# Four edits to a twelve-sublayer cross-attention network on one core: semaphores released a stage later, query norms of four heads in one bank, two more banks in the masked context stages, and weight loads that move into the attention stage

### Which function is being tuned?

```python
# L0_xattn: 16 heads of 128; queries and keys normalised per head
q = rmsnorm((layernorm(x) @ Wq).reshape(B, S, 16, 128), gq)   # x * rsqrt(mean(x*x) + 1e-5) * g
k = rmsnorm((ctx @ Wk).reshape(B, 1601, 16, 128), gk)
out = softmax(q @ k.T / sqrt(128)) @ v ; x = x + out @ Wo
# L1_xattn, L3_xattn: 16 query heads on 8 key heads, no norm, keys hidden by a mask
scores = where(mask, q @ k.T / sqrt(128), -inf) ; out = softmax(scores) @ v
# L0_attn (rotary, 4 groups of 4 heads), L3_attn (16 heads with biases): causal self-attention
# L0_ffn: 32 experts, the best 6 of each token, and two shared experts
```

### What does the change do?

Four things are edited.

1. `stage`, `fetch`, `wide_attention` and `ffn_L0` lose the barrier behind the clears. The clears stay on SP. The semaphores go onto a list (`release_later`) and come free for reuse only when the next block has closed (`release_cleared`), that is behind the barrier of that block.
2. The queries of the first cross-attention get a function of their own, `normalised_queries`. The unscaled query (times the gains) is folded at once and copied into `QT`. The sums of squares of four heads go into one bank, 32 partitions each, by four products with 32 columns of ones. One root and one reciprocal serve four heads. A product with a constant matrix (`c_row_pick`, 256 KB, a new load) spreads a head's row of reciprocals over all partitions, and DVE multiplies `QT` by it in place. The plain `head_queries` of the other cross-attentions keeps its order of work.
3. In the masked context stages `V_BANKS` and `M_BANKS` have two banks each.
4. In `wide_attention` SP issues the first group, the tables and the biases, then comes the layernorm; the other groups, `w_o` and the expert weights are issued by SP within the attention's stage. `w_o` has a semaphore of its own, on which PE waits at `join(0)`.

```diff
@contextmanager
def stage(nc, *names):
...
         with nc.Block() as block:
             yield block, sems
+        release_cleared()
         for s in sems.values():
             nc.sync.sem_clear(s)
-        nc.all_engine_barrier()
+        release_later(ctx)
...
def fetch(nc, *pairs):
...
         nc.sync.sem_clear(arrived)
-        nc.all_engine_barrier()
+        release_later(ctx)
...
+def normalised_queries(nc, M, A, Wq, WkT, g_q, g_k):
...
+                def fold(h):
+                    pe.wait_ge(S["q_ready"], h + 1)
+                    if h >= 2:
+                        pe.wait_ge(S["kept"], h - 1)
+                    nc.tensor.matmul(M.bank[4 + h % 2], wkT[:, h, :], q[:, h % 2, :], start=True, stop=True).then_inc(S["folded"], 1)
+
+                def sum_squares(b):
+                    pe.wait_ge(S["squared"], 4 * b + 4)
+                    if b >= 2:
+                        pe.wait_ge(S["rooted"], b - 1)
+                    for j in range(4):
+                        last = nc.tensor.matmul(M.bank[2 + b % 2][32 * j:32 * j + 32, :], M.ones[:, 0:32],
+                                                sq[:, (4 * b + j) % 8, :], start=True, stop=True)
+                    last.then_inc(S["summed"], 1)
+
+                def spread(h):
+                    pe.wait_ge(S["inverted"], h // 4 + 1)
+                    if h >= 2:
+                        pe.wait_ge(S["scaled"], h - 1)
+                    nc.tensor.matmul(M.bank[6 + h % 2], pick[:, h % 4, :], root[:, h // 4 % 2, :], start=True,
+                                     stop=True).then_inc(S["spread"], 1)
...
+                for n in range(HEADS + 7):
+                    if n < HEADS:
+                        project(n)
+                    if n % 4 == 0 and 1 <= n // 4 <= BATCHES:
+                        sum_squares(n // 4 - 1)
+                    if 1 <= n <= HEADS:
+                        fold(n - 1)
+                    if n >= 7:
+                        spread(n - 7)
...
-    V_BANK, T_BANK, M_BANK, X_BANK = 3, 4, 5, 6
+    V_BANKS, M_BANKS = ((3, 7), (5, 6)) if kind == "mask" else ((3,), (5,))
...
-                        if g >= 1:
-                            pe.wait_ge(S["shifted"], NT * g)
+                        if g >= len(M_BANKS):
+                            pe.wait_ge(S["shifted"], NT * (g + 1 - len(M_BANKS)))
...
+        load_group(0)
...
         layernorm(nc, M)
...
+            @block.sync
+            def _(sp):
+                load_group(1)
+                sp.dma_start(wo[:, :, :], wo_src).then_inc(S["wo_in"], 16)
+                for g in range(2, GROUPS):
+                    load_group(g)
+                if then:
+                    then()
+                sp.wait_ge(S["wo_in"], 16)
...
                 def join(u):
                     g, t = divmod(u, 4)
                     pe.wait_ge(S["o_copied"], u + 1)
+                    if u == 0:
+                        pe.wait_ge(S["wo_in"], 16)
```

More of the change, by code:

```diff
@@ L32, in unique, with release_later, release_cleared @@
     return f"{name}_{SERIAL[0]}"
+HELD, BLOCKS = [], [0]
+def release_later(ctx):
+    HELD.append((BLOCKS[0], ctx.pop_all()))
+def release_cleared():
+    BLOCKS[0] += 1
+    while HELD and HELD[0][0] < BLOCKS[0]:
+        HELD.pop(0)[1].close()
 @contextmanager
@@ new lines, in normalised_queries, with sb @@
+def normalised_queries(nc, M, A, Wq, WkT, g_q, g_k):
+    BATCHES = HEADS // 4
+    with ExitStack() as ctx:
+        def sb(name, shape):
+            return ctx.enter_context(nc.sbuf_tensor(unique(name), shape, F32))
+        wq, wkT, pick = sb("wq_sb", [P, KD, HEADS * HD]), sb("wkT_sb", [P, HEADS, CDIM]), sb("row_pick", [P, 4, P])
+        g, q, sq, root = sb("gain", [P, 4]), sb("q_head", [P, 2, TOK]), sb("q_square", [P, 8, TOK]), sb("q_root", [P, 2, TOK])
+        fetched = ctx.enter_context(fetch(
+            nc, (wq[:, :, :], Wq.rearrange("(k p) f -> p k f", p=P)), (wkT[:, :, :], WkT), (pick[:, :, :], A["c_row_pick"]),
+            (g[:, 0:1], g_q.rearrange("(p o) -> p o", o=1)), (g[:, 1:2], g_k.rearrange("(p o) -> p o", o=1))))
+        layernorm(nc, M)
+        with stage(nc, "step", "projected", "q_ready", "squared", "summed", "rooted", "inverted", "folded", "kept", "spread",
+                   "scaled") as (block, S):
@@ L163, in project @@
                                                 start=k == 0, stop=k == KD - 1)
[L164 to L169, removed]
+                    last.then_inc(S["projected"], 1)
                 def fold(h):
-                    pe.wait_ge(S["qn_ready"] if norm else S["q_read"], h + 1)
+                    pe.wait_ge(S["q_ready"], h + 1)
@@ L187, in _ @@
             @block.scalar
             def _(act):
[L189 to L203, removed]
+                for n in range(HEADS + 2):
+                    if n < HEADS:
+                        act.wait_ge(S["projected"], n + 1)
+                        if n >= 8:
+                            act.wait_ge(S["summed"], n // 4 - 1)
+                        nc.scalar.square(sq[:, n % 8, :], M.bank[n % 2]).then_inc(S["squared"], 1)
+                    if n % 4 == 0 and 1 <= n // 4 <= BATCHES:
+                        b = n // 4 - 1
+                        act.wait_ge(S["summed"], b + 1)
+                        if b >= 2:
+                            act.wait_ge(S["spread"], 4 * (b - 1))
+                        nc.scalar.activation(root[:, b % 2, :], M.bank[2 + b % 2], ACT.Sqrt, bias=M.eps[:, 0:1],
+                                             scale=1.0 / HD).then_inc(S["rooted"], 1)
+                    if 1 <= n <= HEADS:
+                        act.wait_ge(S["folded"], n)
+                        nc.scalar.copy(M.QT[:, :, n - 1, :], M.bank[4 + (n - 1) % 2].rearrange(
+                            "p (b q) -> p b q", b=BATCH)).then_inc(S["kept"], 1)
@@ L208, in _ @@
                 fetched(dve)
[L209 to L228, removed]
@@ new lines, in _ @@
+                step(nc.vector.tensor_tensor(g[:, 2:3], g[:, 0:1], g[:, 1:2], ALU.mult))
+                for n in range(HEADS + 7):
+                    if n < HEADS:
+                        dve.wait_ge(S["squared"], n + 1)
+                        if n >= 2:
+                            dve.wait_ge(S["folded"], n - 1)
+                        nc.vector.tensor_scalar(q[:, n % 2, :], M.bank[n % 2], g[:, 2:3], None, ALU.mult).then_inc(S["q_ready"], 1)
+                    if n % 4 == 1 and 1 <= n // 4 <= BATCHES:
+                        b = n // 4 - 1
+                        dve.wait_ge(S["rooted"], b + 1)
+                        nc.vector.reciprocal(root[:, b % 2, :], root[:, b % 2, :]).then_inc(S["inverted"], 1)
+                    if n >= 7:
+                        h = n - 7
+                        x = M.QT[:, :, h, :]
+                        dve.wait_ge(S["spread"], h + 1)
+                        dve.wait_ge(S["kept"], h + 1)
+                        nc.vector.tensor_tensor(x, x, M.bank[6 + h % 2].rearrange("p (b q) -> p b q", b=BATCH),
+                                                ALU.mult).then_inc(S["scaled"], 1)
@@ L1385, in wide_attention @@
             nc.sync.sem_clear(sem)
-        nc.all_engine_barrier()
+        release_later(semaphores)
 def attention_L0(nc, M, A, then=None):
@@ L1818, with __init__ @@
     E, F = 32, 96
-    def __init__(self, nc, A, ctx):
+    def __init__(self, nc, A, ctx, semaphores):
         E, F = self.E, self.F
@@ L2265, in constants @@
          "c_replace": np.where(same & later, -1.0e5 * HD ** 0.5, np.where(same, 0.0, NEG)).astype(f32)}
+    pick = np.zeros((P, 4, P), f32)
+    for j in range(4):
+        pick[32 * j, j, :] = 1.0
+    C["c_row_pick"] = pick
     C["c_pair_heads"] = (row[:, None] // SEQ == np.arange(32)[None, :] // 16).astype(f32)
```

126 lines of the change are left out of this document (70 added, 56 removed).

### What does the profiler show before the change?

One profiled execution on the slowest core, in us unless ns is written; L12 is line 12 of the kernel. 1 busy time (PEld: TensorE's weight loads), 2 busy tenths in 40 slices (PEclk: granted clock), 3 DMA queues, 4 the chain that ended last, 5 costly groups with the idle time before them and its releaser, 6 DMA issues. The chain is left out here.

```text
span 3848.4 us, 36893 instructions
## 1 busy us (share of the span) xinstructions
PE 3043.1 (79%) x10814; PEld 1539.6 (40%) x10814; DVE 2425.6 (63%) x3834; ACT 1675.8 (44%) x3333; POOL 1085.5 (28%) x940
## 2 busy tenths in 40 slices
PE   6799999998498979999802368888835689998696
PEld 2344444444265634444501223333324334444363
DVE  7588888885065527777295547777753357775145
ACT  3355555553142226666201146666611146664241
POOL 0013333335000005666200006565610035665000
PEclk9899999999698989999855579999966899999898
DMA  1200000000600020110001010000000111100301
GB/s 39 87 1 18 18 18 18 18 10 1 172 1 1 1 90 27 35 35 10 11 6 51 18 34 9 18 10 1 1 30 11 39 71 35 35 27 1 101 1 39
DMA packets 73351, 110.38 MB, mean 29 GB/s; under 512 B 15776, under 2 KB 61760, under 8 KB 71744
## 3 DMA queue, kind: packets, MB, share of 16 engines
q1 hardware_dynamic: 73152, 108.03, 8.7%
HBM read 106.96 MB, written 1.05 MB: 28 GB/s over the span
## 5 line engine op out<-in xcount | busy, mean ns | idle before, releaser
L695 POOL TENSOR_TENSOR acc<-acc,probs 128x512 f32<-128x512 f32 (+2 forms) x768 | 981.3, 1278 | 803.0 <-ACT probs L514 779.5
L395 PE MATMUL psum<-QT,ctxT 128*128 128x512 f32 (+1 forms) x1248 | 638.9, 598 | 30.8 <-DMA ctxT<-in_ctx_T 28.2
L412 PE MATMUL psum<-probs,ctx_rows 128*128 128x512 f32 (+1 forms) x1248 | 638.9, 598 | 17.1 <-ACT QT L507 6.4
L595 DVE TENSOR_TENSOR probs<-probs,psum 128x512 f32<-128x512 f32 (+2 forms) x832 | 558.6, 676 | 40.8 <-PE psum L436 40.8
L533 ACT COPY probs<-psum 128x512 f32<-128x512 f32 (+2 forms) x624 | 363.8, 583 | 299.5 <-PE psum L395 296.0
L349 PE MATMUL psum<-wk_sb,ctxT 128*128 128x512 f32 (+1 forms) x832 | 391.8, 599 | 29.0 <-DMA ctxT<-in_ctx_T 17.3
L618 DVE SCALAR_TENSOR_TENSOR top<-psum,hidden,top 128x512 f32<-128x512 f32 (+1 forms) x384 | 287.6, 749 | 157.2 <-ACT probs L533 154.9
L692 POOL COPY acc<-probs 128x512 f32<-128x512 f32 x64 | 45.4, 709 | 1165.2 <-ACT probs L514 1165.2
L412 PEld LDWEIGHTS psum<-probs,ctx_rows 128*128 128x128 f32 (+1 forms) x1248 | 233.0, 191 | 325.7 <-issue 274.2
L468 ACT ACTIVATE ksq<-psum 128x1024 f32<-128x1024 f32 (+1 forms) x208 | 212.5, 1022 | 304.5 <-PE psum L349 301.3
L514 ACT ACTIVATE probs<-probs,hidden 128x512 f32<-128x512 f32 (+1 forms) x416 | 299.3, 724 | 59.0 <-DVE probs L595 58.8
(11 more groups left out here) (410 smaller groups left out, 4006.9 us busy)
## 6 DMA issues: line engine op xcount, KB each, us to landing
ctx_rows<-in_ctx_rows SPq DMA_DIRECT2D x24, 832.0 KB, 4.4
ctxT<-in_ctx_T SPq DMA_DIRECT2D x24, 800.5 KB, 5.2
ctxT<-in_ctx_T SPq DMA_DIRECT2D x8, 792.5 KB, 4.3
wq_sb<-in_L_xattn_Wq SPq DMA_DIRECT2D x3, 2048.0 KB, 7.8
wo_sb<-in_L_xattn_Wo SPq DMA_DIRECT2D x3, 2048.0 KB, 9.7
wd<-in_L_ffn_wd SPq DMA_DIRECT2D x1, 3072.0 KB, 11.9
w_q<-in_L_attn_w_aq SPq DMA_DIRECT2D x8, 256.0 KB, 3.5
w_o<-in_L_attn_w_ao SPq DMA_DIRECT2D x1, 2048.0 KB, 10.5
```

The source lines that it names most:

```text
L395: nc.tensor.matmul(M.bank[i % BANKS][0:m, :], key, M.QT[:, s, HG * (g % U):HG * (g % U + 1), :], start=True, stop=True).then_inc(S["scored ...
L412: last = nc.tensor.matmul(M.bank[V_BANK], rows[0:m, s % 2, t, :], probs[0:m, j % RING, :], start=t == 0, stop=t == NT - 1)
L595: nc.vector.tensor_tensor(x, x, M.bank[M_BANK][0:m, :], ALU.subtract).then_inc(S["shifted"], 1)
L695: nc.gpsimd.tensor_tensor(a, a, x, ALU.add).then_inc(S["summed"], 1)
```

### How long did it take before?

| | us |
|---|---|
| median of three runs | 3847.69 (3847.55 to 3851.03) |
| the profiled execution | 3850.31, of which its span 3848.4 |
| busy in it: PE, DVE, ACT, POOL | 3043.1, 2425.6, 1675.8, 1085.5 |
| granted PE clock, mean | 0.894 of 2.4 GHz |
| queries of the first cross-attention (16.4 to 104.1) | 87.7 |
| masked context stages (1413.0 to 1857.0 and 3095.4 to 3539.6) | 444.0 and 444.2 |
| from the first load to the first product, self-attention of block 0 | 57.1 |
| the same in block 3 | 32.9 |

### Did it help?

The kernel now needs 4.0% less time.

The changed kernel takes 3692.66 us (median of four runs, 3690.46 to 3696.74) against 3847.62 of the kernel before: a ratio of 0.9597, with a 95% interval of 0.9581 to 0.9614. That is a gain of 155 us (149 to 161), where 140 were forecast. The profiled execution took 3690.46 us, the lowest of the four runs; its span is 3688.7.

The account below looks back on a forecast made before the run. DVE bounds the queries, PE the masked stages, DMA the first self-attention's start, SP the seams. Gains of 43.4 (barriers), 18.4 (queries), 9.9 (banks) and 68.4 (loads) sum to 140.1 us, giving 3707 us, range 3690 to 3737.

Parts of the forecast that it names:

- the discount: Barriers: 8.4 us of clears that stay ahead of loads and 3 us lost in entering blocks, taken off the gain.
- The gross sum: Barriers: 50.3 us for 83 barriers and 501 clears plus 7.1 for twenty further barriers, together 57.4 us.
- its 20 x 0.35: Twenty barriers of `fetch`, `wide_attention` and `ffn_L0` with one to four clears, 0.35 us each, given as 7.1 us.
- The split: Stage seams: 83 barriers at 0.28 us make 23.2 us, 501 clears at 0.054 us make 27.1 us.
- The rival that half of the barriers' time would stay: Stage seams: engines start next work no sooner, half of the 43 us stays, 3729 us; chance 0.11.
- The tail: Queries, behind the last fold: 9.3 us of work plus 3.4 for four spreads at half clock, 12.8 us.
- The rival of serial sums: Queries: the four small products of a group run one after the other, 10.3 us more, 3718 us; chance 0.13.
- The drain that the Trainium skill names: Queries: a tiling mode change drains the engine, 0.42 us per group, 1.7 in all; worked out but not charged.
- The 0.33 us of the late spread: Masked stages: L436 starts 0.33 us late, waiting for DVE's last subtraction; 30 such pairs make 9.9 us.
- it could be 12: Banks, upper bound: 12 us gained if the first value product is freed as well.
- The rival of loads in the way: Attentions of `wide_attention`: loads beneath slow block 0's 130 us by a tenth, 13 us less gain, 3720; chance 0.09.
- the one rival that would have made the kernel slower: Masked stages: PE's clock falls to its lower level; one whole stage at half clock gives 4121 us; chance 0.02.

Follow-up runs that it names:

- only_banks: The two banks each for `V_BANKS` and `M_BANKS` in the masked stages, alone in the kernel before: 3829.31 us, ratio 0.9961.
- spread_later: Changed kernel with the spread of the reciprocals (L528) and the multiplication behind it one tile later in the masked stages: 3679.04 us, ratio 0.957.

### Why was the prediction right, and where it was too low?

The direction, the range (3690 to 3737) and the order of the four terms held. The range held by 2.7 us only, since two of the terms were mis-sized on the same side.

| | forecast | alone, by the runs | by the traces |
|---|---|---|---|
| barriers, with the seams of the loads | 46.0 | 53.5 (48.5 to 58.8) | 58.5 |
| queries | 18.4 | 17.3 (12.7 to 21.9) | 18.5 |
| banks | 9.9 | 15.0 (9.6 to 20.0) | 14.6 |
| loads, without their seams | 65.8 | 68.1 (63.1 to 73.1) | 66.6 |

The last column takes the barriers from the seams of the trace before (all but the last), the banks from the rhythm of the pairs, the other two from the stages' lengths before and after.

**Barriers: the step that failed is the discount.** The gross sum was right: 57.4 forecast (its 20 x 0.35 is 7.0, not 7.1), while the stretches from release to release of all seams, summed, were 58.8. The split was roughly right too: 28.3 measured for the 83 barriers where 23.2 were forecast, some 23 for the clears where 27.1 were. Of this the prediction took off 11.4 us, for starts that wait for a load issued behind the clears and for the entry into blocks. Such losses are there. Stage by stage, four traces with barriers (each where its own edit isn't) against two without, the stages that fell short of their barrier lost some 14 us in sum: the stage ahead of the first self-attention and the load-bound stages of blocks 1 to 3 some 1 us each, as forecast, and three short stages between the context stages of blocks 2 and 3, where the granted clock came out lower (0.73 to 0.66 in the first), 2.8 together. But other stages gained some 12 beyond their barrier, 3.6 of it the context stage of block 2, and the two cancel to some 57. The prediction had only losses in its list: it treated what follows a removed wait as at best unchanged. Part of these gains isn't the barriers': the stage behind 1188.4 counts with 1.5 us, but took 165.7 us in `only_banks`, which has its barrier, against 165.5 in the changed kernel and 169.0 in the kernel before. By the runs, 53.5, some of this cancelling belongs to the one execution that was profiled; executions of the same kernel differ by 3 to 10 us here, and the profiled one of before was among the slowest of its kernel, that of after the fastest. How much of the discount would hold on average is therefore known only to some 5 us.

The rival that half of the barriers' time would stay (3729) fell: the first work of a stage starts 0.1 us behind the release wherever no load is missing.

**Queries: right, by its own steps.** Forecast 69.2 from the first product to the last multiplication, 0.5 of it for the new load; measured 67.5 (17.17 to 84.71), and the load and the start cost 0.7. PE up to the last fold: 55.9 forecast, 55.7 measured (17.17 to 72.8), though the sum counted ten spreads ahead of the last fold where the order of work has nine, 0.86 us too many. The tail: 12.8 forecast, 11.9 measured; behind the idle of 2.71 us in the reciprocal the granted clock is 0.50, as forecast, but only up to 81.5, so that the four spreads take 1.9 us more than at full clock, not 3.4. The rival of serial sums fell with the 1.00 us of a group, where four in a row would be 3.4. A group takes 0.14 more than its columns need, starts 0.09 late, and the fold behind it steps by 0.96 instead of 0.86: 0.33 us, 1.3 for the four groups, where the sum charged nothing. The drain that the Trainium skill names ("TensorEngine Tiling (Array Packing)", section Key Properties) is thus no more than 0.33 us at each group here, where the prediction worked out 0.42 for it.

**Banks: right mechanism, wrong size.** The 0.33 us of the late spread came out as forecast, and the term asked only for them. The step that failed is the count of what hangs on one bank. A pair got 0.49 us shorter: 0.33 from the spread's start, 0.09 from the first value product and the score ahead of it, which no longer wait for ACT's copy, and 0.07 because the spread itself runs 0.89 us instead of 0.96. The prediction had the value product as a bound ("it could be 12") and left the last out. The period of the pairs was 26.05; it is 25.56 now and 24.99 in `spread_later`, so more than 0.33 was to be had.

**Loads: right, in both blocks.** What is late next is the landing of the mask table. The second group, `w_o` and the experts are in no wait of the attention. The rival of loads in the way, 13 us, fell: the attention of block 0 took 0.75 us longer (970.75 to 1106.21 against 134.7), no more than kernels without these loads differ by, and that of block 3 took the same time.

**Clock in the masked stages.** It stayed at 0.97 to 0.98 with PE at 94%; the one rival that would have made the kernel slower found no trace.

### What carries over to other kernels?

Barriers between stages are paid in full by every engine, and what is queued ahead of them on one engine (here clears of semaphores, 0.054 us each) is paid by all; if the semaphores can be freed a stage later, nearly all of it comes back (53.5 of 58.8 us here). Size a bank that is used once per period by the whole period against what its products need, not by the one wait that the profile names. A load belongs behind those whose landing starts the stage: issue order on one queue was worth 68 us here, and 15 to 19 more with the context ahead of the output weights.

### What did the runs show of the hardware beyond the forecast?

A barrier right behind another one, with nothing in between, still costs 0.33 us. A stage of 576 us came out 5 us longer in each of two single executions, one with only the barrier ahead of it and one with all barriers but that; why stays open. Loads that kept SP's queue full beneath an attention of 135 us cost it 1 us at most (135.2 to 135.6 with them, 134.5 to 135.3 without). Single issues on SP took up to 7.0 us there, and up to 7.2 in the kernel before, where nothing computed beside them.
